# A graph attention layer and a ternary FFN on one core: the pairs' stage works on three pairs in a turn

## What was changed

- The pairs' stage becomes a pipeline of three pairs: turn i projects pair p + 1 = i, does the scores, the softmax and the first four transposes of pair p = i - 1, and the last two transposes and the product with v2 of pair f = i - 2. There are ten turns in place of nine. `q2` has two buffers, and the banks are placed anew.
- In a pair's end, ScalarE writes `hT_hi` for both halves at once. For six pairs of eight GpSimd makes the low part `hT_lo`, and VectorE for the last two.
- Output projection: two parts, not three, run in the turn without projections, and the rest is mixed with the last pair's transposes and products.
- The maximum of `b1` over the partitions is made by a PE transpose and a VectorE reduction in the values stage, in place of GpSimd's `partition_all_reduce` in the pairs' stage; `hidden_scale` moves along.
- `bo` is added in stage 1 by VectorE (it was GpSimd, after the pairs). `b2` is still added by GpSimd, now within the FFN loop, each part held back by `relu_done`.
- Transfers: tables are zeroed in another order, the key blocks 10 to 12 are fetched one step later, the mask tables are loaded with ten transfers in place of fifteen, and the weight stream's turns are shared out anew.

```diff
-G_STAGE1, G_VALUES, G_PAIRS = (2, 4, 4, 4, 4, 3, 3, 3), (2, 1, 2, 1, 2, 1, 2, 1), (4, 3, 3, 3, 3, 3, 3, 3)
+G_STAGE1, G_VALUES, G_PAIRS = (1, 3, 4, 4, 4, 4, 4, 3), (2, 1, 2, 1, 2, 1, 2, 1), (4, 2, 3, 3, 3, 3, 4, 3)
-BANK_PROJ, BANK_SCORE, BANK_TURN, BANK_PV = 0, 3, 5, (7, 6)
+BANK_PROJ, BANK_SCORE, BANK_TURN, BANK_PV = 0, 3, 5, (2, 7)
...
 # SyncE
-            for t in range(2):
-                set_table(t)
+            set_table(0)
...
-            for t in range(2, TABLES):
+            for t in range(1, 4):
                 set_table(t)
-            fetch_keys(1)
-            sp.dma_start(b1c[:], b1).then_inc(const_in, 16)
...
                     fetch_slab(3 * i + 3 + j)
+                    if i == 0 and j == 0:
+                        set_table(TABLES - 1)
+                        fetch_keys(1)
+                        sp.dma_start(b1c[:], b1).then_inc(const_in, 16)
+                        sp.wait_ge(moments, 3)
+                        sp.dma_start(bor, bo.partition_broadcast(P)).then_inc(bo_in, 16)
...
-                if k % 2 == 0 and KO + 2 + k // 2 < BLOCKS:
-                    fetch_keys(KO + 2 + k // 2)
+                if k % 2 == 0 and 0 < k and KO + 1 + k // 2 < BLOCKS:
+                    fetch_keys(KO + 1 + k // 2)
...
-                    for n in range(NT):
+                    for n, till in ((0, 1), (1, NT)):
                         for t in (TABLES - 1, *range(TABLES - 1)):
                             sp.wait_ge(scattered[t], 16 * len(range(t, CH, TABLES)))
...
 # GpSimd
-            split_slot(1, KO + 4, STAGE2)
-            for i in range(2, PAIRS + 1):
-                split_slot(2, KO + 3 + i, STAGE2 + 2 * i - 1)
-                split_slot(0, KO + 4 + i, STAGE2 + 2 * i)
-                if i == 4:
-                    pool.wait_ge(b1_max, 1)
-                    g.partition_all_reduce(hs[:, 1:2], hs[:, 0:1], P, bass.bass_isa.ReduceOp.max).then_inc(b1_all, 1)
+            def pv_low(f):
+                pool.wait_ge(pv_hi, f + 1)
+                g.tensor_tensor(hT_lo[:, f], pv_whole[:], hT_hi[:, f].bitcast(F32), ALU.subtract).then_inc(pv_lo, 1)
+            for i in range(1, PAIRS):
+                split_slot(2, KO + 4 + i, STAGE2 + 2 * i + 1)
+                if i > LAG:
+                    pv_low(i - LAG - 1)
+                split_slot(0, KO + 5 + i, STAGE2 + 2 * i + 2)
+                if i == 1:
+                    split_slot(1, KO + 4, STAGE2)
...
-            for n in range(NT):
-                g.tensor_tensor(xs[:, n], xs[:, n], bor[:], ALU.add).then_inc(bo_added, 1)
...
                 pool.wait_ge(h2_made[n], 2)
+                pool.wait_ge(relu_done, 4 * n + 4)
                 g.tensor_tensor(xs[:, n], xs[:, n], b2r[:], ALU.add).then_inc(b2_added, 1)
...
 # VectorE, stage 1 and values
+                if s in BO_AT:
+                    dve.wait_ge(bo_in, 16)
+                    dve.wait_ge(h_made, 2 * NT)
+                    n = BO_AT.index(s)
+                    v.tensor_tensor(xs[:, n], xs[:, n], bor, ALU.add).then_inc(bo_added, 1)
...
+                if s == STAGE1 + 3:
+                    hidden_scale()
...
 # VectorE, a turn after the change
+                p, f = i - LAG, i - LAG - 1
+                turn(f, 2)
+                turn(f, 3)
+                norm(f, 4)
+                norm(f, 5)
+                if i == TURNS - 1:
+                    thresholds()
+                mask_scores(p, 0)
+                mask_scores(p, 1)
+                turn(f, 4)
+                turn(f, 5)
+                if i == PAIRS:
+                    sum_magnitudes()
+                mask_scores(p, 2)
+                mask_scores(p, 3)
+                norm(p, 0)
+                norm(p, 1)
+                project_out(i, 0)
...
+                pv_sum(f, 0)
+                pv_sum(f, 1)
...
+                turn(p, 0)
+                turn(p, 1)
+                mask_scores(p, 4)
+                mask_scores(p, 5)
+                if f >= PAIRS - 2:
+                    pv_low(f)
+                norm(p, 2)
+                norm(p, 3)
+                project_out(i, 1)
...
 # TensorE, a turn after the change
+                p, f = i - LAG, i - LAG - 1
+                proj(i, 0)
+                score(p, 0)
+                proj(i, 1)
+                turn(f, 4)
+                turn(f, 5)
+                score(p, 1)
+                proj(i, 2)
+                pv(f, 0)
+                pv(f, 1)
+                turn(p, 0)
+                turn(p, 1)
+                proj(i, 3)
+                score(p, 2)
+                proj(i, 4)
+                proj(i, 5)
+                turn(p, 2)
+                turn(p, 3)
...
+            for i in range(TURNS - 1):
                 stage2(i)
-            for y in range(3):
+            last = PAIRS - 1
+            for y in range(2):
                 out_part(y, (6,))
...
+            out_part(2, range(4))
+            turn(last, 4)
+            turn(last, 5)
+            out_part(2, range(4, 7))
+            out_part(3, range(3))
+            pv(last, 0)
+            pv(last, 1)
+            out_part(3, range(3, 7))
+            out_part(4, range(2))
```

More of the change, by code:

```diff
@@ L57 @@
 NEAREST = 2.0 ** -126
+BO_AT = (3, 4, 5)
+WO_FIRST = 3
 WO_BY_POOL = (3, 4, 6, 7)
@@ L67 @@
 VALUE_PARTS = [(n, c) for n in range(NT) for c in range(2)]
-H_BANKS = ((6, 7), (0, 1), (6, 7))
+H_BANKS = ((2, 7), (0, 1), (2, 7))
+O_BANKS = (0, 1, 3, 4, 5, 6)
+LAG = 1
+TURNS = PAIRS + LAG + 1
 Y_PARTS = [(n, c) for n in range(NT) for c in range(2)]
@@ L142, in gnn_ffn_kernel @@
         edges.close()
[L143 to L146, removed]
+        qk_hi = [[sb("q2_hi0", [P, N], F32R, pairs), sb("k2_hi", [P, N], F32R, pairs)]]
+        qk_lo = [[sb("q2_lo0", [P, N], F32R, pairs), sb("k2_lo", [P, N], F32R, pairs)]]
         pv_tail = sb("pv_tail", [P, N], F32, pairs)
@@ L150, in gnn_ffn_kernel @@
         pT_lo = [sb(f"pT_lo{h}", [P, NT, N], F32R, pairs) for h in range(2)]
+        qk_hi.append([sb("q2_hi1", [P, N], F32R, pairs), qk_hi[0][1]])
+        qk_lo.append([sb("q2_lo1", [P, N], F32R, pairs), qk_lo[0][1]])
         pairs.close()
@@ L199, in gnn_ffn_kernel @@
         scattered = [sem(f"scattered{t}") for t in range(TABLES)]
-        table_in = [sem(f"table_in{n}") for n in range(NT)]
+        table_in = [sem(f"table_in{n}") for n in range(2)]
         mask_made = [sem(f"mask_made{n}") for n in range(NT)]
@@ L228, in w2_ready @@
             else:
[L229 removed]
+                eng.wait_ge(pool_lo, 2 * i + j - 2 - (i == 2))
         @block.sync
@@ L538, in _ @@
                              bank[b][:].rearrange("p (a b c) -> p a b c", a=4, b=2), ACT.Copy).then_inc(v2_hi_made, 1)
[L540 to L631, removed]
-                    pv_out(p, 1)
@@ L634, in _ @@
-            for i in range(PAIRS + 1):
-                stage2(i)
             def signs(t, u, m):
@@ L641, in signs, with split_out, split_pair @@
                 a.activation(sgn[:, m, u], stream[:, 2 * m + u], ACT.Sign, bias=thr[:, m:m + 1]).then_inc(sgn_made, 1)
+            def split_out(k):
+                slot = WO_IN_SLOT[k % 3]
+                eng.wait_ge(raw_in[slot], 16 * ((KO + 5, KO + 12, KO + 13)[k % 3] + k // 6))
+                eng.wait_ge(slab_done, STAGE3)
+                a.activation(wo_hi[:, k - 3], raw[:, slot], ACT.Copy).then_inc(w_hi_made, 1)
+            def split_pair(j):
+                slot = (2, 0)[j]
+                eng.wait_ge(raw_in[slot], 16 * (KO + 4 + j))
+                eng.wait_ge(slab_done, STAGE2 + 1 + j)
+                a.activation(w_hi[:, slot], raw[:, slot], ACT.Copy).then_inc(w_hi_made, 1)
@@ new lines, in exp, with turn @@
+            def exp(p, k):
+                if 0 <= p < PAIRS:
+                    eng.wait_ge(score_max, p * 6 + k + 1)
+                    a.activation(probs[:, k], probs[:, k], ACT.Exp, bias=sm[:, 0, k:k + 1], scale=-1.0,
+                                 accum_out=sm[:, 2, k:k + 1]).then_inc(exped, 1)
+            def turn(p, k):
+                if 0 <= p < PAIRS:
+                    n, h = k // 2, k % 2
+                    eng.wait_ge(turned_done, p * 6 + k + 1)
+                    a.activation(pT_hi[h][:, :, n * P:(n + 1) * P],
+                                 bank[BANK_TURN + (k + 1) % 2][:, 0:N].rearrange("p (a b) -> p a b", a=NT),
+                                 ACT.Copy).then_inc(turn_hi, 1)
@@ new lines, in pv_move, with pv_out @@
+            def pv_move(p, h):
+                if 0 <= p < PAIRS:
+                    rows, others = slice(HD * h, HD * h + HD), slice(HD * (1 - h), HD * (1 - h) + HD)
+                    eng.wait_ge(pv_done, p * 2 + h + 1)
+                    a.activation(pv_tail[rows], bank[BANK_PV[h]][others, 0:N], ACT.Copy).then_inc(pv_moved, 1)
+            def pv_out(p):
+                if 0 <= p < PAIRS:
+                    eng.wait_ge(pv_summed, p * 2 + 2)
+                    a.activation(hT_hi[:, p], pv_whole[:], ACT.Copy).then_inc(pv_hi, 1)
```

(248 more changed lines are left out.)

188 lines of the change are left out of this document (16 added, 172 removed).

## The program it belongs to

```
x: 384 x 1024; src, dst, edge_type: 12,672 edges
h = layernorm(x)
mask = -inf (384 x 384); mask[src, dst] = softplus(edge_type_weights)[edge_type - 1]
       # the last edge of a cell wins; an empty diagonal gets softplus(weights)[3]
q, k, v = h @ wq.T + bq, h @ wk.T + bk, h @ wv.T + bv
q2, k2, v2 = q @ wiq.T + biq, k @ wik.T + bik, v @ wiv.T + biv   # 16 heads of 64
attn = softmax(q2 @ k2.T / 8 + mask) per head
x = x + (attn @ v2) @ wo.T + bo
W1, W2 = clip(round(W / (mean(|W|) + 1e-5)), -1, 1) for each FFN weight
x = x + relu(layernorm(x) @ W1.T + b1) @ W2.T + b2                # 4096 hidden
```

## Where the time went without the edit

| what | before |
|---|---|
| median of three executions | 549.55 us |
| profiled execution: its time, its span | 549.69 us, 547.7 us |
| granted clock, mean | 0.965 |
| PE busy | 480.7 us (88%) |
| DVE busy | 353.2 us (64%) |
| ACT busy | 325.1 us (59%) |
| POOL busy | 198.7 us (36%) |
| POOL scatters (L414), 99 | 103.2 us busy, 48.6 us idle before them |
| DVE `tern` (L957), mean of 64 | 1347 ns |
| PE in 155 to 195 us: busy, granted clock | 26.91 us, 0.83 |
| PE in 380 to 420 us (FFN loop): busy | 40.00 us |

### Profiler output for the unedited kernel

The page is one execution under the profiler, slowest core; times in us unless marked ns, Lnnn a source line. Parts: engine busy times, 40 slices in busy tenths (PEclk is TensorE's granted clock), DMA queues, the critical chain, the costliest instruction groups (busy, mean ns, idle before and its releaser), DMA issues.

```text
span 547.7 us, 8074 instructions
## 1 busy us (share of the span) xinstructions
PE 480.7 (88%) x2610; PEld 369.8 (68%) x2610; DVE 353.2 (64%) x755; ACT 325.1 (59%) x555; POOL 198.7 (36%) x169
## 2 busy tenths in 40 slices
PE   1999999999767659889889899978999999999992
PEld 1899999998656558678767768755555555555551
DVE  4486766664326777777877876996656656556552
ACT  7367776564349257667666765216665665665741
POOL 4557777766678024251635254631000000000001
PEclk9989999999989689999899999979999999999997
DMA  8989998957698932531553436303665665665613
GB/s 302 354 302 382 369 332 277 310 205 244 237 353 288 347 125 78 193 139 54 191 193 119 151 117 230 106 10 91 217 212 191 210 205 187 220 195 192 220 44 115
DMA packets 38100, 113.76 MB, mean 208 GB/s; under 512 B 7286, under 2 KB 11580, under 8 KB 38076
## 3 DMA queue, kind: packets, MB, share of 16 engines
q1 hardware_dynamic: 34908, 113.41, 59.0%
q0 software_dynamic: 3168, 0.06, 0.4%
HBM read 108.82 MB, written 4.62 MB: 207 GB/s over the span
## 4 chain that ended last, share of the span: by engine, by line
PE 55%; DVE 17%; DMA 11%; ACT 6%; issue 5%; SPq 2%; POOL 1%; POOLq 0%; DVEq 0%
PE bank L1235 15%; PE bank L1269 15%; PE bank L1045 7%; PE bank L1046 7%; PE bank L1047 7%; DMA stream<-in_ffn_slabs 5%; DVE probs L854 4%; DMA mask_table<-value,cell 3%; DVE pT_lo L861 3%; ACT probs L568 2%; DMA b1c<-in_b 2%; DVE hT_lo L880 2%; PE bank L1182 2%; DVE probs L845 2%; DVE pv_whole L871 1%
## 5 line engine op out<-in xcount | busy, mean ns | idle before, releaser
L414 POOL DMA_INDIRECT mask_table<-value,cell x99 | 103.2, 1043 | 48.6 <-issue 31.1
L957 DVE SCALAR_TENSOR_TENSOR tern<-stream,thr,sgn 128x1024 f16<-128x1024 f32 x64 | 83.7, 1347 | 20.7 <-PE bank L1269 20.4
L517 ACT ACTIVATE stream<-stream 128x1024 f32<-128x1024 f32 x64 | 67.6, 1056 | 36.4 <-DMA stream<-in_ffn_slabs 35.7
L1235 PE MATMUL bank<-h_hi,tern 128*128 128x384 f16 (+2 forms) x272 | 83.6, 317 | 1.0 <-DVE h_lo L977 1.0
L1235 PE MATMUL bank<-h_lo,tern 128*128 128x384 f16 (+2 forms) x272 | 83.6, 317 | 0.0
L641 ACT ACTIVATE sgn<-stream,thr 128x1024 f16<-128x1024 f32 x64 | 69.8, 1134 | 0.4 <-DMA stream<-in_ffn_slabs 0.4
L743 DVE TENSOR_TENSOR w_lo<-raw,w_hi 128x1024 fp32r<-128x1024 f32 x33 | 40.5, 1227 | 39.2 <-ACT w_hi L501 39.2
L1045 PE MATMUL bank<-hT_hi,w_hi 128*128 128x384 f32 x184 | 62.2, 338 | 2.4 <-DVE w_lo L743 2.4
L1046 PE MATMUL bank<-hT_lo,w_hi 128*128 128x384 f32 x184 | 62.0, 337 | 0.0
L1047 PE MATMUL bank<-hT_hi,w_lo 128*128 128x384 f32 x184 | 62.0, 337 | 0.0
L454 POOL TENSOR_TENSOR xs<-xs,raw 128x512 f32<-128x512 f32 x2 | 2.5, 1269 | 162.6 <-ACT raw L682 162.6
(11 more groups left out here) (156 smaller groups left out, 1024.2 us busy)
## 6 DMA issues: line engine op xcount, KB each, us to landing
stream<-in_ffn_slabs SPq DMA_DIRECT2D x128, 512.0 KB, 4.3
raw<-in_w_slabs SPq DMA_DIRECT2D x56, 512.0 KB, 5.5
probs<-key_scratch SPq DMA_DIRECT2D x12, 512.0 KB, 6.2
mask_table<-zeros SPq DMA_DIRECT2D x4, 576.0 KB, 8.6
mask_table<-value,cell POOLq DMA_INDIRECT x99, 5.3
xs<-in_x SPq DMA_DIRECT2D x3, 512.0 KB, 4.9
out<-xs SPq DMA_DIRECT2D x6, 256.0 KB, 2.2
hT_lo<-mask_table SPq DMA_DIRECT2D x6, 192.0 KB, 3.8
```

The source lines that it names most:

```text
L414: g.indirect_dma_start(out=tables[t], out_offset=bass.IndirectOffsetOnAxis(ap=cell[:, c:c + 1], axis=0), in_=value[:, c:c + 1], in_offset= ...
L517: a.activation(stream[:, g % 4], stream[:, g % 4], ACT.Abs, accum_out=gacc[:, g:g + 1]).then_inc(gamma_done, 1)
L957: v.scalar_tensor_tensor(out=tern[:, m, u], in0=stream[:, 2 * m + u], scalar=thr[:, m:m + 1], in1=sgn[:, m, u], op0=ALU.is_gt, op1=ALU.min ...
L1235: ins = t_.matmul(bank[BANK_HID + u][:, at], tern[:, 0, u, ko * P:(ko + 1) * P], h[:, ko, at], start=(ko == 0 and part == 0), stop=(ko == ...
```

## Measured

The edit hardly moved the run time (-0.41%).

The changed kernel took 547.86 us (median of 20), beside 550.55 us for the kernel before in the same runs. The ratio is 0.9959, with a 95% interval of 0.994 to 0.9979: faster by 0.4%, where 16 us (3%) were forecast.

A forecast was written before the change was run, and what follows sets the result against it. It took one pair's chain of scores, softmax, transposes and product, passing between PE, DVE and ACT, to bound each turn. Terms 14 + 2 + 2 - 2 = 16 us gave 534 us, range 523 to 544 us.

The forecast's parts named there:

- The forecast that 2.0 of PE's 2.5 us of idle time in a turn go, 14 us in all: Pairs' stage: with a pair's tail in the next turn, PE works during waits; turns fall from 18.2 to about 16.2 us.
- The forecast that POOL's added subtraction only gives back part of DVE's saving: Pairs' stage: DVE's load falls from 14.3 to roughly 13 us a turn; POOL's added subtraction takes an estimated 0.9 us.
- The forecast that the start stays tied to the scatters, and that five fewer mask transfers save 2 us: Start of attention: tied to the scatters' end near 177 us; five fewer transfers at 0.43 us or more save about 2 us.
- the delay of the scatters that the forecast named as a risk: Before the pairs: later table zeroing and bo on DVE delay scatters several microseconds; with slower turns, about 554 us; slower 0.09.
- The forecast of 2 us from `bo` leaving POOL: After the pairs: two ternary operations take 4.62 us, elsewhere 1.35 us each on average; without bo additions on POOL, 2 us gained.
- The forecast that the tenth turn and the thinner filling cost 2 us: Pairs' stage and output projection: the added turn and thinner output filling cost about 2 us.
- The forecast that the FFN loop does not change: FFN loop: full of PE work, so no change; the b2 additions fit in DVE's slack.

## Afterwards

### Why the prediction was wrong

The main cause: two of six normalizations of the probabilities in a turn, VectorE operations of 0.42 us, were held up by GpSimd's subtractions, which took back what the pipeline of three pairs gained. The changed kernel took 547.86 us, beside 550.55 us before. With the normalization in a form that also writes out a maximum, and that did not wait for GpSimd, it took 529.42 us, and with GpSimd's subtraction started after the normalizations 530.08 us; both took full turns from 17.5 us to about 15.25 us, with PE busy nearly all the time. The same form in the kernel before, with GpSimd held back from the second stretched operation as well, took 551.22 us beside 551.41 us.

Six full turns in the middle of the pairs' stage took 110.27 us before the change and 108.44 us after it. With the collisions cleared they took 110.26 us in the old order and 91.40 us in the new one. In that old order one turn took 21.6 us, as PE waited 3.2 us in it for the low part of a weight slab; with six of its other turns, of 17.6 us, it would be 105.5 us. By these two figures the pipeline is worth an estimated 14 to 19 us there, and the change as it was made realized 1.8 us of it.

- **The forecast that 2.0 of PE's 2.5 us of idle time in a turn go, 14 us in all.** This step failed: the six turns gained 1.8 us. The mechanism was right, but something else held PE in its place. PE's waits changed their cause: before the change they were for low parts of transposes and for scores, after it for the normalization, 10.5 us in the six turns. In the version without the collision the gain was larger than forecast, 2.9 us a turn (18.2 to 15.25), since PE's own busy time fell too, from 15.7 to 15.25 us.
- **The forecast that POOL's added subtraction only gives back part of DVE's saving.** This is where the failure came from. The forecast had seen a stretched operation, 1.32 us in place of 0.42, but charged it to the wrong subtraction and as DVE's busy time. The added one (1.01 us; 0.9 estimated) met no normalization. The old ones did: the new order put the first normalization of a pair at 282.16 us, the very moment at which GpSimd's subtraction for a slab starts. Stretching of DVE in a turn, which stood on the chain of waits in both kernels, went from 0.9 + 0.7 to 2.16 + 1.14 us. DVE's busy time in a turn stayed near 14.5 us where 13 were forecast; in the version with GpSimd's subtraction held back it was 11.8 us. The term that was missed is when POOL's existing work starts in the new turn.
- The Trainium skill (SBUF — State Buffer, section Who interferes with whom) says that `tensor_scalar` can run in a mode that uses the port pair VectorE shares with GpSimd, that whichever engine issues first keeps the pair for its whole instruction and that the form that also writes out its accumulator does not contend. The traces agree: 2.58 us beside a GpSimd operation of 2.36 us, and never over 0.62 us in the other form. In each of the six turns the longer stretch came where both started within 0.01 us of each other, and there it was the normalization that waited.
- **The forecast that the start stays tied to the scatters, and that five fewer mask transfers save 2 us.** The first half was right: the last table of the first mask block is called for at 177.34 us (176.93 before), so the delay of the scatters that the forecast named as a risk did not come either. The 2 us did not come: the first scores are masked at 182.79 us (182.71 before), and the merge of the second block starts later, at 186.60 us in place of 185.18, as it waits for a transfer of twice the size.
- **The forecast of 2 us from `bo` leaving POOL.** The direction was right: three ternary operations went from 7.91 to 3.67 us, and a wait of PE of 4.0 us for the normalized nodes vanished. How much of this is due to `bo` was not tried by itself, as `hidden_scale` left the same stretch of DVE's work; and PE's wait for the low part of the normalized nodes grew from 1.0 to 2.6 us.
- **The forecast that the tenth turn and the thinner filling cost 2 us.** Too small. PE waited 4.0 us for the low part of slab 6 of the output projection's weights, and for 3.1 us after that its granted clock was 0.50, with passes of 0.43 us. With the high part of that slab made earlier the kernel took 542.52 us, 5.3 us less.
- **The forecast that the FFN loop does not change.** Right: 171.06 us before and 171.08 us after, from the first output product to the end. The additions of `b2` within it are GpSimd's, and not DVE's as the forecast has it.

Pair 1's `k_hi`, ScalarE's copy that comes once in a turn, is 4.3 us earlier than before, and from pair 7's `k_hi` to the end it takes 236.5 us in place of 233.0 us. With the turns' 1.8 us that is the whole difference of the two spans, 2.6 us. The loss at the end is that of slab 6: with its high part made earlier the same stretch took 231.4 us.

### What to carry to other kernels

When a pipeline is reordered, look not only at how busy each engine will be but at which operations of VectorE and GpSimd will start side by side; two that met in one turn here met in every full turn, as the order repeats. Where a trace shows an operation of one engine at two durations, find what runs beside the long ones before pricing a new order. A collision that costs little in one order (0.6 us in a turn here) can cost the whole gain in the next, and another form of the operation, a little slower, can be the cheaper one.

### What the runs showed of the hardware that was not expected

- A VectorE normalization of 0.42 us lasted 2.58 us when it started at the same time as a GpSimd subtraction of 2.36 us. VectorE's `hT_lo`, which reads two buffers, took 1.27 us in place of 0.56 us in the kernel before when it started within such a subtraction. Reading a transposed bank and one buffer, VectorE took the same 1.01 us for two operations beside a subtraction as without one (1.02 us).
- Writing out a maximum as well costs 0.19 us (0.61 in place of 0.42 us) and a read of 0.08 us, and takes the stretching away altogether (0.62 us at most in the three runs with that form).
- After PE had stood still for 4.0 us its granted clock was 0.50 (the 1.2 GHz level) for 3.1 us, with passes of 0.43 us, before they were back at 0.23 us. This window of the changed kernel shows it:

```profile
328.00:332.30 4.30, 0.27 (x4) 0.06 (x2) 3.94 (x6) 1.69 (x3) 2.34 (x1) 0.97 0.70 283
332.30:335.40 3.10, 3.10 (x9) 2.52 (x9) 0.06 (x1) 0.00 (x0) 0.00 (x0) 0.50 0.00 1
335.40:338.00 2.60, 2.60 (x13) 2.12 (x13) 0.33 (x2) 0.00 (x0) 0.00 (x0) 0.99 0.00 0
```

- Two of the six turns of the changed kernel took 19.3 and 19.0 us with a granted clock of 0.91. In the two versions of the changed kernel without the collision the clock was 1.00 over the six turns. That PE's pauses lowered it fits these rows, but it was not tried by itself.
